# Four batches of a four-layer transformer stack: from a loop over pairs in step to one program ordered by a list scheduler

## The chip, the cores and the metric

The kernel runs on one core of a Trainium2 chip. The core has five engines that run their own instruction lists and meet at semaphores: TensorE (PE in the rows) for matrix products, VectorE (DVE), ScalarE (ACT), GpSimd (POOL), and SyncE (SP), which here issues DMAs. TensorE writes to PSUM, eight banks of 128 partitions by 512 float32. The metric is device time in microseconds (us).

## The reference

Four layers run one after another on x of shape (4, 256, 256), four batches that do not depend on each other. Everything is float32.

```
x-layer (layers 0 and 3):  q = LN(x) Wq / 8;  k, v = ctx Wkv;  16 heads of 64
    x += tanh(ga) * softmax(q k^T, masked) v Wo
    x += tanh(gf) * gelu(LN(x) W1) W2              # 256 -> 1024 -> 256
layer 1:  x += self attention, causal, 16 heads of 16, rotary, two experts by token (qkv and dense each twice)
          x += cross attention to ctx, 16 heads of 8
          x += two-expert gated MLP: silu(h Wg) * (h Wu) Wd, 256 -> 688 -> 256
layer 2:  m = ctx Wmem;  c = softmax(x m^T / 16) m;  g = sigmoid([x, c] Wgate + b);  x = RMS(x + g c)
```

## The kernel before

The program is a loop of two passes (`ITERS`), and a pass takes two batches, the slots s = 0 and 1, through all four layers in step: both slots do a stage before either goes on to the next. The body is written out in full; only the pass is a loop. `schedule()` writes two lists by hand, one that TensorE follows (`matrix_order`) and one that VectorE, ScalarE and GpSimd follow (`vector_order`). A step is named by (kind, phase, s, i); phases 0 and 4 are the attentions of the x-layers, 6 and 10 their feed-forwards, 1 and 2 self and cross attention, 5 the MLP, 3 the fusion of layer 2.

An x attention goes head by head: `scores` on TensorE for two heads side by side (64 rows each), mask and maximum on VectorE (`masked`, `negmax`), exponentials with row sums on ScalarE (`probs`), division on VectorE (`divide`), four transposes on TensorE (`probsT`) and their copy on ScalarE, then `values` for four heads. Self and cross attention go in groups of four heads, 32 rows of the array each: `scores` only for the row maximum, which VectorE writes next to the queries; `again` transposes queries and maxima; `flipped` gives transposed scores, of which ScalarE takes exponentials straight into `probsT`; `values` multiplies by the values and by ones.

PSUM banks come from rings by kind (`RINGS`): five banks for scores of an x attention, two for its transposes, one for values, three shared by the rest, seven for self and cross attention. A step waits until its bank's last reader is done (`wait_free`). Weights sit in SBUF; w_kv, w_q, w_o are shared by layers 0 and 3, and the feed-forward's, the MLP's and the next feed-forward's weights take turns in one region. SP's queue loads each when the last slot has filled the bank of the step that used the region last. At the end of a pass SP stores both outputs, waits until all engines have come to an end (`engines_done`), clears the semaphores and opens the next pass (`iteration_open`).

## Time and profile before

| what | us |
|---|---|
| median of three runs (1073.22 to 1078.67) | 1078.39 |
| profiled execution | 1073.67 |
| its span, first to last instruction | 1071.5 |
| TensorE busy | 959.2 (90%) |
| VectorE busy | 477.1 (45%) |
| ScalarE busy | 426.2 (40%) |
| GpSimd busy | 38.9 (4%) |
| mean granted TensorE clock, of full speed | 0.944 |

Busy time is the time in which at least one instruction of the engine runs. TensorE's instructions overlap and their ends are modelled, so a busy TensorE is not one at its peak; the spacing of starts says more. A float32 product counts as two instructions in the profile. The granted clock is 1.00 at 2.4 GHz and 0.50 at 1.2 GHz; a number between is a mean over time. Idle time of an engine is given with what ended it, after an arrow.

### The profile page before, as it was taken

Reading aid. Unit: us, or ns where it says so; the run is one execution under the profiler, and the core shown is the slowest. Engines: PE = TensorE matmul, PEld = TensorE weight load, DVE = VectorE, ACT = ScalarE, POOL = GpSimd, SP = SyncE. Lnnn points to the kernel's source line nnn. Section 1 sums busy time; section 2 is a strip of 40 time slices with the busy share of each in tenths; the row PEclk is TensorE's granted clock in tenths of the full one; section 3 lists DMA queues with packets and bytes.
Section 4 is the critical chain, followed back from the end, with each engine's and each line's share of the span. In section 5 each row is a group of like instructions: output and inputs, shape, how many; then the busy total and the mean of one; then the engine's idle time right before and its main releaser. Section 6 shows DMA issues by size and latency. Waiting matters only on the chain.

```text
span 1071.5 us, 16795 instructions
## 1 busy us (share of the span) xinstructions
PE 959.2 (90%) x6224; PEld 701.2 (65%) x6224; DVE 477.1 (45%) x1821; ACT 426.2 (40%) x1102; POOL 38.9 (4%) x62
## 2 busy tenths in 40 slices
PE   4998998979969989898978989988799799898998
PEld 3765885655548767667846658756655587676677
DVE  2198235653433214593123952447343331148920
ACT  2597212322330024793245953034223200448921
POOL 3001100000000001000000100000000000010000
PEclk9999999896789999999989999989867999999999
DMA  7310313000000020000322003400000000200022
GB/s 230 113 43 1 118 43 117 2 2 1 1 2 1 1 79 1 1 2 1 118 64 80 2 1 118 144 16 2 1 1 1 1 1 1 79 0 2 1 67 81
DMA packets 25396, 41.14 MB, mean 38 GB/s; under 512 B 2496, under 2 KB 18960, under 8 KB 25312
## 3 DMA queue, kind: packets, MB, share of 16 engines
q1 hardware_dynamic: 22656, 33.25, 9.1%
q10 hardware_dynamic: 1744, 3.28, 1.0%
q0 software_dynamic: 912, 3.51, 1.0%
q8 instruction: 52, 0.85, 0.3%
q14 instruction: 32, 0.26, 0.1%
HBM read 38.98 MB, written 1.05 MB: 37 GB/s over the span
## 4 chain that ended last, share of the span: by engine, by line
PE 65%; DVE 22%; issue 6%; ACT 4%; ACTq 1%; POOL 1%; DMA 1%; SPq 0%; POOLq 0%; DVEq 0%
PE bank L777 33%; PE bank L793 10%; DVE masked L1234 9%; PE bank L766 7%; DVE probs L1255 5%; PE bank L648 4%; PE bank L802 4%; PE bank L689 3%; PE bank L753 2%; DVE qT L1265 1%; DVE h L1272 1%; DVE rsum L1247 1%; ACT probsT L1064 1%; ACT probs L1046 1%; PE bank L716 1%
## 5 line engine op out<-in xcount | busy, mean ns | idle before, releaser
L1046 ACT ACTIVATE probs<-masked,negmax 128x256 f32<-128x256 f32 x256 | 127.2, 500 | 14.7 <-DVE negmax L1234 14.2
L1234 DVE CUSTOM_DVE_ANT_0 masked<-bank,media 128x256 f32<-128x256 f32 x256 | 97.2, 419 | 67.0 <-PE bank L648 64.5
L1064 ACT ACTIVATE probsT<-bank 128x512 f32<-128x512 f32 (+1 forms) x128 | 59.3, 550 | 123.5 <-PE bank L689 73.8
L716 PE MATMUL bank<-ident,probs 128*128 128x128 f32 x528 | 81.3, 285 | 27.7 <-ACT probsT L953 18.0
L716 PEld LDWEIGHTS bank<-ident,probs 128*128 128x128 f32 x528 | 56.0, 141 | 62.7 <-ACT probsT L953 31.3
L777 PE MATMUL bank<-hT,w_gu 128*128 128x256 f32 (+1 forms) x384 | 84.7, 380 | 3.5 <-DVE hT L1210 3.5
L1255 DVE TENSOR_SCALAR probs<-probs,rsum 128x256 f32<-128x256 f32 x256 | 82.1, 363 | 4.6
L953 ACT ACTIVATE probsT<-bank 128x512 f32<-128x512 f32 x132 | 75.9, 581 | 12.7 <-PE bank L716 12.7
L777 PEld LDWEIGHTS bank<-hT,w_gu 128*128 128x128 f32 (+1 forms) x384 | 67.9, 179 | 19.3 <-DVE hT L1210 4.0
L648 PE MATMUL bank<-kT,qT 64*128 64x256 f32 x512 | 71.5, 400 | 0.0
L753 PE MATMUL bank<-probsT,v 128*64 128x256 f32 x512 | 64.8, 397 | 3.6 <-ACT probsT L953 3.6
L1241 DVE TENSOR_REDUCE qc_tmp<-bank 128x2 f32<-128x512 f32 x64 | 39.8, 685 | 56.1 <-PE bank L648 56.1
L1295 DVE SCALAR_TENSOR_TENSOR x<-bank,gates,x 128x512 f32<-128x512 f32 x16 | 12.0, 751 | 117.6 <-PE bank L793 117.5
L777 PE MATMUL bank<-hT,w_q 128*128 128x256 f32 x256 | 57.2, 381 | 5.2 <-ACT hT L986 5.2
L777 PEld LDWEIGHTS bank<-hT,w_q 128*128 128x128 f32 x256 | 48.0, 190 | 14.1 <-ACT hT L986 7.8
L793 PE MATMUL bank<-w_o,qT 128*128 128x256 f32 x256 | 57.0, 381 | 0.0
L777 PE MATMUL bank<-hT,w 128*128 128x256 f32 x256 | 56.9, 379 | 0.0
L793 PE MATMUL bank<-w,g_act 128*128 128x256 f32 x256 | 56.4, 380 | 0.0
L648 PEld LDWEIGHTS bank<-kT,qT 64*128 64x128 f32 x512 | 45.9, 186 | 13.2 <-issue 10.1
L986 ACT ACTIVATE hT<-bank,gains 128x256 f32<-128x256 f32 x40 | 19.6, 543 | 85.1 <-PE bank L802 85.1
L793 PEld LDWEIGHTS bank<-w_o,qT 128*128 128x128 f32 x256 | 48.0, 190 | 7.7 <-issue 1.5
L793 PEld LDWEIGHTS bank<-w,g_act 128*128 128x128 f32 x256 | 48.3, 190 | 6.7
(154 smaller groups left out, 1419.7 us busy)
## 6 DMA issues: line engine op xcount, KB each, us to landing
w<-L_W SPq DMA_DIRECT2D x8, 1024.0 KB, 6.3
w_kv<-L_Wkv SPq DMA_DIRECT2D x8, 512.0 KB, 4.7
w_q<-L_Wq SPq DMA_DIRECT2D x4, 1024.0 KB, 7.5
w_o<-L_Wo SPq DMA_DIRECT2D x4, 1024.0 KB, 10.2
w_gu<-L_v_gate SPq DMA_DIRECT2D x2, 688.0 KB, 4.4
w_gu<-L_l_gate SPq DMA_DIRECT2D x2, 688.0 KB, 5.7
w_gu<-L_v_up SPq DMA_DIRECT2D x2, 688.0 KB, 6.9
w_gu<-L_l_up SPq DMA_DIRECT2D x2, 688.0 KB, 8.1
```

The costliest lines, as they stand in the source:

```text
L648: last = mm(bank_of(key)[:, t * T:t * T + n], q[r:r + rows, j, tok(t)], k[r:r + rows, j, 0:n], start=True, stop=True, tile_position=(r, 0))
L716: last = tr(PT[:, at:at + P], probs[:, m % PROBS, t, k * P:(k + 1) * P], ident[:, :])
L753: last = mm(O[XD * (a % 2):XD * (a % 2) + XD, T * (a // 2):T * (a // 2) + T], v[s][:, k, hd * XD:(hd + 1) * XD], pt[:, k * T:(k + 1) * T], ...
L766: last = mm(O[32 * a:32 * a + 32, at + q0:at + T], columns, pt[:, k * T:k * T + T - q0], start=first and k == 0 and at == 0, stop=final an ...
L777: last = mm(bank_of(key)[0:rows, cols], stationary, moving, start=(n == 0), stop=(n == len(terms) - 1))
L793: last = mm(bank_of(key)[:, wide(t)], tiles[:, k, tok(t)], weights, start=(n == 0), stop=(n == len(terms) - 1))
L802: last = tr(bank_of(key)[:, n * P:(n + 1) * P], tile, ident[:, :])
L953: return nc.scalar.activation(dst, src, ACT.Copy, scale=scale)
L1046: last = nc.scalar.activation(probs[:, m % PROBS, t, :], scores, ACT.Exp, bias=negmax[:, m % SMALL, t:t + 1], scale=sign, accum_out=sums[: ...
L1064: nc.scalar.activation(probsT[:, n % PTS, 0:cols], src[:, 0:cols], ACT.Exp, scale=sign).then_inc(free, 1)
L1234: last = nc.vector.tensor_tensor_reduce(out=masked[:, buf, t, 0:cols], in0=bank_of(step)[:, t * T:t * T + cols], in1=mask, scale=1.0, scal ...
L1255: last = ts(p_t, p_t, rsum[:, m % SMALL, t:t + 1], None, ALU.mult)
```

## The change

The loop is gone. All four batches stand in one program, b = 0 to 3, batch b in slot b mod 2, so that at most two are in work; a batch's steps are no longer tied to the other slot's. `streams(b)` gives each batch's TensorE steps as lists that keep their own order, `needs(st)` what a step depends on (with 9 us for a weight load), `WORK` a planned length on each engine. `schedule()` goes through them once when the program is built: each time it takes the step that can start first; on TensorE, among those within 0.04 us, attention goes ahead of the rest, then the lower batch. It writes an order of its own for TensorE, VectorE, ScalarE and GpSimd. A step takes whichever of the eight banks comes free first. The copy of an x attention's transposed probabilities goes to ScalarE or VectorE, whichever has less planned: 40 of 128 go to VectorE.

`out`, `ff2` and `down` are cut into parts between which other steps may stand (`PARTS`). SP loads x, context and masks by batch, stores a batch when it is done and loads the next one's x into its place. The loads of layer 0 at the end of the last pass are gone, and w_ckv moves from ScalarE's queue to SP's. The rotary tables' set-up stands among the steps. `probs` has five buffers where it had six.

```diff
-ITERS = B // SLOTS
+ROUNDS = B // SLOTS
...
-RINGS = {"scores": (0, 5), "probsT": (5, 2), "values": (7, 1), "others": (5, 3), "flips": (0, 7)}
+PROBS, PTS, SMALL, MASKED = 5, 8, 8, 2
+PHASES = {0: "x", 1: "self", 2: "cross", 4: "x"}
 
 TOGETHER = {"x": 2, "self": 4, "cross": 4}
-PROBS, PTS, SMALL, MASKED = 6, 8, 8, 2
-LAG_D, LAG_T, LAG_O = 2, 5, 7
-PHASES = {0: "x", 1: "self", 2: "cross", 3: "mem", 4: "x"}
+
+PARTS = {("out", 0): 4, ("out", 4): 4, ("out", 1): 2, ("out", 2): 1, ("ff2", 6): 4, ("ff2", 10): 4, ("down", 5): 4}
+
...
+WORK = {
...
+    ("scores", "cross"): [("PE", .85), ("DVE", .56)],
...
+def streams(b):
+
+    def r(kind, phase, n, first=0, by=1):
+        return [(kind, phase, b, i) for i in range(first, n, by)]
+    main = r("ctxT", 0, 1) + r("kproj", 0, 2) + r("hT", 0, 1) + r("kproj", 0, 4, 2)
+    for i in range(4):
+        main += r("qproj", 0, i + 1, i) + r("vproj", 0, i + 1, i)
+    main += r("out", 0, 4) + r("hT", 6, 1) + r("ff1", 6, 4) + r("ff2", 6, 4) + r("hT", 1, 1)
+    main += r("qk", 1, 1) + r("v", 1, 2) + r("stackT", 1, 2) + r("qk", 1, 2, 1) + r("stackT", 1, 4, 2)
+    main += r("out", 1, 2) + r("hT", 2, 1) + r("cq", 2, 1) + r("stackT", 2, 4, 2)
+    main += r("out", 2, 1) + r("hT", 5, 1) + r("gateup", 5, MT) + r("down", 5, 4)
+    main += r("hT", 3, 1) + r("mscores", 3, 1) + r("mprobsT", 3, 1) + r("mvalues", 3, 1) + r("mctxT", 3, 1) + r("mgate", 3, 1)
+    main += r("hT", 4, 1) + r("qproj", 4, 4) + r("out", 4, 4) + r("hT", 10, 1) + r("ff1", 10, 4) + r("ff2", 10, 4)
...
+        lists.append(r("rot", 1, 1))
+    for phase in PHASES:
+        lists += [r("scores", phase, H, 0, TOGETHER[PHASES[phase]]), r("values", phase, 4)]
+        lists += [r("probsT", phase, H)] if PHASES[phase] == "x" else [r("again", phase, 4), r("flipped", phase, H, 0, 4)]
...
+ATT = {"values": 0, "probsT": 1, "again": 1, "flipped": 1, "scores": 2}
+
+
+SLACK, HELD = .04, 6
+
+
+def rank(st):
+    return (st[0] in ATT, st[2], ATT.get(st[0], 3))
...
 def schedule():
 
-
...
+    lists = [[b, steps, 0] for b in range(B) for steps in streams(b)]
+    waiting = [st for b in range(B) for st in vector_only(b)]
+    free = {"PE": 0.0, "DVE": 0.0, "ACT": 12.0, "POOL": 0.0}
...
+    while True:
+        choices = []
+
+        got = []
+        gone = [released(h) for h in holder]
+        for entry in lists:
+            b, steps, at = entry
+            if at == len(steps):
...
+                best = sorted((g, n) for n, g in enumerate(gone) if g is not None)[:banks]
+                if len(best) < banks:
...
+            t0 = min(g[0] for g in got)
+            t, entry, st, best = min((g for g in got if g[0] <= t0 + SLACK), key=lambda g: rank(g[2]))
+            choices.append((t, 0, "PE", (entry, st, best)))
...
+                to = w[1][0]
+                if to == "any":
+                    load = {q: max(free[q], t) + sum(work(s)[g][1] if work(s)[g][0] != "any" else .5 for s, g, _ in queue[q]) for q in ("ACT", "DVE")}
+                    to = min(load, key=load.get)
+                    if to == "DVE":
+                        by_dve.add(st)
+                queue[to].append((st, 1, ended[st, 0] + TO_VECTOR))
...
-            with sp.Fori(0, ITERS) as it:
-
-                sp.wait_ge(x_free, it * (16 * SLOTS) + 16 * SLOTS)
-                load_x(it * SLOTS)
...
-
-                    wait_drained(sp, ("ff2", 10, s, 0))
-                    sp.dma_start(out[it * SLOTS + s].rearrange("(t p) d -> p t d", p=P), x[s][:, :, :]).then_inc(x_free, 16)
-
-                sp.wait_ge(engines_done, 4)
-                sp.sem_clear(range(per_iteration[0], per_iteration[-1] + 1))
-                sp.sem_inc(iteration_open, 1)
...
+                last = r == ROUNDS - 1
+
+                wait_filled(sp, ("qproj", 0, c, 3))
+                wait_filled(sp, ("vproj", 0, c, 3))
+                load_kvq(3)
+                wait_filled(sp, ("out", 0, c, 0))
+                load_o(3)
+                wait_filled(sp, ("ff2", 6, c, 0))
+                load_mlp()
+                wait_filled(sp, ("down", 5, c, 0))
+                load_ff(3)
+                if not last:
+                    wait_filled(sp, ("qproj", 4, c, 3))
+                    wait_filled(sp, ("vproj", 4, c, 3))
+                    load_kvq(0)
+                    wait_filled(sp, ("hT", 10, b, 0))
+                    load_ctx(b + SLOTS)
+                    load_masks(b + SLOTS)
+                store(b)
+                if not last:
+                    sp.wait_ge(stored[0], 16 * (r + 1))
+                    load_x(b + SLOTS)
+                    wait_filled(sp, ("out", 4, c, 0))
+                    load_o(0)
+                    wait_filled(sp, ("hT", 10, c, 0))
+                    load_ctx(c + SLOTS)
+                    load_masks(c + SLOTS)
+                    wait_filled(sp, ("ff2", 10, c, 0))
+                    load_ff(0)
+                store(c)
+                if not last:
+                    sp.wait_ge(stored[1], 16 * (r + 1))
+                    load_x(c + SLOTS)
+
...
-            with pe.Fori(0, ITERS) as it:
-                for step in matrix_order:
...
-                pe.drain().then_inc(engines_done, 1)
-
-                pe.wait_ge(iteration_open, it + 1)
+            for step in matrix_order:
+                kind, phase, b, i = step
+                s = b % SLOTS
+                if kind == "rot":
...
+                elif kind == "probsT":
+                    n = head_no[phase, b, i]
+                    if n >= PTS:
+
+                        dve.wait_ge(values_done, readers_no(n - PTS))
+                    wait_filled(dve, step)
+                    copy(probsT[:, n % PTS, :], bank_of(step)[:, :]).then_inc(drained[unit[step][0]], 1)
```

Three places in the orders. Numbers behind names are SBUF tensors: of the first slot qT_84, kT_85, qc_90, kc_91, vc_93, h_79, x_78, of the second qT_102, kT_103, qc_108, kc_109, vc_111, h_97; hT and ctxT are hT_80, ctxT_81 and hT_98 before, hT_81, ctxT_82 and hT_99 after. One row here is a run of like products, x with their count.

TensorE in cross attention, before: the second slot's scores (kc_109 with qc_108), values (vc) and flipped scores follow each other.

```order
L648 MATMUL bank<-kc_109,qc_108 128x256 x8
L766 MATMUL bank<-probsT,vc_93 32x256 x8
L766 MATMUL bank<-probsT,ones 32x256 x8
L689 MATMUL bank<-qc_108,kc_109 128x256 x8
L802 MATMUL bank<-ident,qc_tmp_130 128x128 x2
L648 MATMUL bank<-kc_109,qc_108 128x256 x8
L766 MATMUL bank<-probsT,vc_111 32x256 x8
L766 MATMUL bank<-probsT,ones 32x256 x8
L689 MATMUL bank<-qc_108,kc_109 128x256 x8
L802 MATMUL bank<-ident,qc_tmp_130 128x128 x2
```

The same place after, where the second slot (batch 1) is in cross attention and the first (batch 0) in its MLP.

```order
L1016 MATMUL bank<-ident,h_79 128x128 x4
L1016 MATMUL bank<-ident,qc_tmp_132 128x128 x2
L898 MATMUL bank<-kc_109,qc_108 128x256 x8
L1016 MATMUL bank<-ident,qc_tmp_132 128x128 x2
L993 MATMUL bank<-hT_81,w_gu 128x256 x40
L993 MATMUL bank<-hT_81,w_gu 48x256 x8
L993 MATMUL bank<-ctxT_82,w_memT 128x256 x2
L1016 MATMUL bank<-ident,qc_tmp_132 128x128 x2
L922 MATMUL bank<-qc_108,kc_109 128x256 x8
L1007 MATMUL bank<-w_down,acts_95 128x256 x24
L982 MATMUL bank<-probsT,vc_111 32x256 x8
L982 MATMUL bank<-probsT,ones 32x256 x8
```

Between the scores of batch 1's groups and the flipped scores that depend on them now stand batch 0's gate-and-up (w_gu, 40 + 8 products) and, behind the flipped scores, its down projection (24).

TensorE at the seam between batches, before: the feed-forward of both slots (w_52 and w_53 are its weights), then the loop's branch.

```order
L777 MATMUL bank<-hT_80,w_52 128x256 x8
L802 MATMUL bank<-ident,h_97 128x128 x4
L777 MATMUL bank<-hT_80,w_52 128x256 x8
L777 MATMUL bank<-hT_98,w_52 128x256 x16
L793 MATMUL bank<-w_53,g_act_87 128x256 x16
L793 MATMUL bank<-w_53,g_act_105 128x256 x16
L947 REGISTER_ALU
L805 REGISTER_ALU
L805 COMPARE_AND_BRANCH
```

After, where batch 0 ends in the first slot and batch 2 begins there, while the second slot has batch 1 in its last x attention.

```order
L970 MATMUL bank<-probsT,v_104 64x256 x8
L993 MATMUL bank<-hT_81,w_52 128x256 x16
L1016 MATMUL bank<-ident,h_79 128x128 x2
L943 MATMUL bank<-ident,probs 128x128 x8
L1007 MATMUL bank<-w_53,g_act_87 128x256 x16
L993 MATMUL bank<-ctxT_82,w_kv 128x256 x4
L898 MATMUL bank<-kT_103,qT_102 128x256 x12
L943 MATMUL bank<-ident,probs 128x128 x4
L1016 MATMUL bank<-ident,h_79 128x128 x4
L993 MATMUL bank<-ctxT_82,w_kv 128x256 x4
```

The feed-forward of batch 0 is followed by batch 2's first key products (w_kv), with scores and transposes of batch 1 around them; the transposes of h_79 are of batch 2's context (x2), then of its normalized x (x4).

ScalarE around a feed-forward, before, at the end of an x attention.

```order
L953 ACTIVATE probsT<-bank 128x512
L1046 ACTIVATE probs,sums<-masked,negmax 128x256 x2
L953 ACTIVATE probsT<-bank 128x512 x5
L986 ACTIVATE hT_80<-bank,gains 128x256 x2
L1001 ACT_TABLE_LOAD
L1001 ACTIVATE g_act_87<-bank 128x512 x2
L986 ACTIVATE hT_98<-bank,gains 128x256 x2
L1001 ACTIVATE g_act_87<-bank 128x512 x2
L1001 ACTIVATE g_act_105<-bank 128x512 x4
```

After, where batch 2 is in its first feed-forward (g_act_87) while batch 3 is in x attention.

```order
L1177 ACTIVATE probsT<-bank 128x512
L1268 ACTIVATE probs,sums<-masked,negmax 128x256 x2
L1177 ACTIVATE probsT<-bank 128x512
L1208 ACTIVATE hT_81<-bank,gains 128x256 x2
L1268 ACTIVATE probs,sums<-masked,negmax 128x256 x4
L1177 ACTIVATE probsT<-bank 128x512
L1231 ACT_TABLE_LOAD
L1231 ACTIVATE g_act_87<-bank 128x512 x4
L1268 ACT_TABLE_LOAD
L1268 ACTIVATE probs,sums<-masked,negmax 128x256 x4
L1177 ACTIVATE probsT<-bank 128x512 x3
L1268 ACTIVATE probs,sums<-masked,negmax 128x256 x8
```

The four gelus of the feed-forward now stand between exponentials of the other batch, with a table load on each side; before there is one ahead of them. In all ScalarE's order has 32 table loads; before it has one ahead of the loop and eight in its body.

## Rows read from the trace of the kernel before

**Rows 1.** Page, busy time by engine, share of the span, instructions.
```profile
PE 959.2 (90%) x6224; PEld 701.2 (65%) x6224; DVE 477.1 (45%) x1821; ACT 426.2 (40%) x1102; POOL 38.9 (4%) x62
```

**Rows 2.** Windows by stage, then pass 2: length, busy PE, PEld, DVE, ACT, POOL, clock, DMA.
```profile
15.60:49.30 33.70, 31.31 (x122) 23.60 (x122) 5.78 (x19) 17.38 (x30) 8.91 (x14) 1.00 0.43 148
49.30:109.00 59.70, 51.89 (x386) 34.40 (x385) 50.17 (x231) 48.74 (x161) 2.75 (x5) 0.97 0.10 37
109.00:186.60 77.60, 74.40 (x370) 58.26 (x368) 29.06 (x118) 17.57 (x35) 4.59 (x6) 1.00 0.27 96
186.60:231.90 45.30, 40.36 (x538) 28.10 (x539) 26.85 (x125) 15.18 (x40) 0.00 (x0) 0.89 0.01 2
231.90:250.00 18.10, 12.83 (x78) 10.11 (x76) 8.50 (x26) 3.96 (x8) 1.38 (x2) 0.84 0.00 1
250.00:311.30 61.30, 56.40 (x514) 30.94 (x514) 21.36 (x32) 18.84 (x40) 0.00 (x0) 0.71 0.01 1
311.30:438.50 127.20, 117.73 (x530) 93.19 (x532) 39.74 (x109) 33.04 (x63) 4.13 (x6) 1.00 0.05 17
438.50:494.50 56.00, 49.38 (x383) 33.08 (x379) 48.57 (x231) 49.47 (x162) 0.00 (x0) 1.00 0.01 1
494.50:544.20 49.70, 42.77 (x201) 37.06 (x201) 7.51 (x19) 9.23 (x14) 1.38 (x2) 0.97 0.24 80
544.20:1071.50 527.30, 479.11 (x3108) 349.97 (x3108) 237.38 (x907) 211.27 (x550) 15.60 (x23) 0.94 0.09 32
```

**Rows 3.** Timeline of TensorE in an x attention: start, length, instruction, count.
```profile
479.87 1.09 PE L716 MATMUL bank<-ident,probs 128*128 128x128 f32 x8
480.90 1.13 PE L648 MATMUL bank<-kT,qT 64*128 64x256 f32 x8
481.96 0.66 PE L716 MATMUL bank<-ident,probs 128*128 128x128 f32 x4
482.55 1.95 PE L753 MATMUL bank<-probsT,v 128*64 128x256 f32 x16
484.43 1.09 PE L716 MATMUL bank<-ident,probs 128*128 128x128 f32 x8
```

**Rows 4.** Timeline of TensorE in self attention, one group of four heads to the next.
```profile
204.76 1.40 PE L648 MATMUL bank<-ks,qs 16*128 16x128 f32 x16
...
208.41 0.61 PE L699 MATMUL bank<-ident_half,causal_half 128*128 128x256 bf16 x4
208.85 0.38 PE L802 MATMUL bank<-ident,q_tok 128*128 128x128 f32 x2
209.16 1.20 PE L648 MATMUL bank<-ks,qs 16*128 16x128 f32 x15
```

**Rows 5.** Timeline in cross attention: a group on TensorE, and ScalarE's exponentials.
```profile
262.62 1.99 PE L648 MATMUL bank<-kc,qc 8*128 8x256 f32 x16
264.56 1.73 PE L766 MATMUL bank<-probsT,vc 128*32 128x256 f32 x16
...
271.43 0.92 PE L766 MATMUL bank<-probsT,vc 128*32 128x256 f32 x8
...
262.35 2.06 ACT L1064 ACTIVATE probsT<-bank 128x512 f32<-128x512 f32 x4 [5.95 <-PE bank L689]
```

**Rows 6.** Timeline of TensorE: last stage, the loop's seam, and the last product.
```profile
494.46 12.35 PE L793 MATMUL bank<-w_o,qT 128*128 128x256 f32 x56
...
508.82 3.62 PE L777 MATMUL bank<-hT,w 128*128 128x256 f32 x16
...
544.20 1.11 PE L802 MATMUL bank<-ident,h 128*128 128x128 f32 x4 [6.73 <-issue]
...
1052.53 13.98 PE L793 MATMUL bank<-w,g_act 128*128 128x256 f32 x64
```

**Rows 7.** Chain of waits in the first 20 us: start, length, what.
```profile
7.83 6.23 ACTq L964
```

**Rows 8.** Groups of ScalarE, by form: a table load.
```profile
L1046 ACT ACT_TABLE_LOAD x4 | 5.1, 1283 | 0.1
```

1812 lines of the change are left out of this document (992 added, 820 removed).

## The prediction

> **What bounds the kernel now.** Read the busy line of the page first [rows 1]. TensorE is busy 959.2 us of 1071.5, the others under 480; so TensorE bounds the program, and 112.3 us of plain idling is what better order could win at most, if every busy microsecond had to be paid. Whether it must be paid the windows tell [rows 2], one row for each stage of the first pass, with the granted clock in the third column from the end; the last row is the whole second pass, whose TensorE time (479.11 us) repeats the first. Four kinds of stage show.
>
> First, dense stages (109 to 186.6 and 311.3 to 438.5): TensorE 74.40 of 77.60 and 117.73 of 127.20, clock 1.00. Second, the two cross-layer attentions ("x attention" below, 49.3 to 109 and 438.5 to 494.5): VectorE 50.17 of 59.70 and ScalarE 48.74, with TensorE at 51.89, so three engines pass each head round and none is full. Third, the small cross attention of layer 1, 8 columns a head (250 to 311.3): TensorE "busy" 56.40 of 61.30, but clock 0.71, VectorE 21.36 and ScalarE 18.84. Its timeline [rows 5] shows why busy is not work there: one group of four heads takes 6.87 us (264.56 to 271.43), and while ScalarE runs its 2.06 us of exponentials, TensorE sits inside a scores step of 1.99 us, which is charged as busy. The granted clock goes between its two levels (1.2 and 2.4 GHz) in this stage. Fourth, seams: 6.73 us of idle TensorE at the loop's end [rows 6], and 15.6 us ahead of the first stage.
>
> **What the same work costs on a full TensorE.** I price each stage by TensorE spacing, start to start, where it does not wait.
> - Dense stages: their busy time, 31.31 + 74.40 + 117.73 + 42.77 = 266.2 us a pass, and 12.83 for the step between self and cross attention (231.9 to 250) [rows 2].
> - x attention: at 479.87 the steps follow without a wait [rows 3]. Transposes of two heads take 1.03 (479.87 to 480.90), a pair's scores 1.06 (480.90 to 481.96), values of four heads 1.88 (482.55 to 484.43). Four heads: 2 x 1.03 + 2 x 1.06 + 1.88 = 6.06, so 1.515 a head, 48.5 for 32 heads, 97.0 a pass, where 115.7 stand now.
> - Self attention: a group without a wait takes 4.40 (204.76 to 209.16) [rows 4]; 8 groups are 35.2, where 45.3 stand.
> - Cross attention is never seen without waits. Above, its bound is the 6.87 it takes now. From below: it runs the four steps of the self group without the mask (208.41 to 208.85, 0.44), with 256 columns where self has 256 and 128 in turn, so 4/3 of the columns; the transposes (208.85 to 209.16, 0.31) are the same. (4.40 - 0.44 - 0.31) x 4/3 + 0.31 = 5.2. With no gap between steps it would be 3.8: a plain product takes 12.35/56 = 0.22 [rows 6], four run side by side, so 16 are 0.88, four steps 3.5, and 0.31. I take 5.2, since it comes from the nearest neighbour at full clock: 41.6 for 8 groups, where 61.3 stand.
>
> A pass needs 266.2 + 12.8 + 97.0 + 35.2 + 41.6 = 452.8 us, two passes 905.6, against 1055.9 for the same windows.
>
> The Trainium skill (Perfetto Trace Analysis, Identifying the Most-Contended Engine) says that matmul busy share is no measure of distance from the limit, and that weight-load busy time is better. The page of this profile has 701.2 us of weight loads. With what stands around the stages (below), matmul busy would put the least time at 1000, weight loads at 743. The cross group's rows agree that busy overstates; that weight loads are nearer to the limit no row shows.
>
> **What the change does to it, part by part.**
> - *Two batches at different stages.* Where the old order has nothing but cross attention, the new one puts 48 products of the other batch's gate-and-up between a group's scores and the rest of it (first place shown with the change). While ScalarE and VectorE work on a group, TensorE has that to do. I count all of the 150.3 us (1055.9 - 905.6) as won, and add back what has no cover:
>  - the first 16 heads: the projections of both batches stand ahead of them, so nothing is left to fill with. They go at the old pace, 59.70/32 = 1.87 a head against 1.515: +5.7. The last 7 heads of batch 3 have no dense work behind them either: 56.00/32 = 1.75, +1.6.
>  - the last norm: out of batch 3 to its feed-forward has no partner. The old program shows that step's length from slot 0's out, 32 of 56 products from 494.46 in 12.35, so over at 501.5, to its first feed-forward product at 508.82 [rows 6]: 7.3, of which 0.5 is transposing: +6.8.
>  - the end: from the last product to the last store, 1071.5 - (1052.53 + 13.98) = 5.0, as now [rows 6].
> - *No loop.* The 6.73 us at the seam go; they are in the windows' difference. In their place batch 2 waits in SP's queue: store of batch 0, then its landing, then the load of x, then statistics and norm. TensorE has the first key products of batch 2 and three score pairs of batch 1 there (second place shown). I take +6 for the two seams of this kind (batch 2 and batch 3), between 0 and 13.5 (twice the old one). SP's queue is in fixed order, so a late store holds the weight loads behind it; the weights behind it are first needed 25 TensorE rows later or more, which hides them.
> - *Start.* ScalarE is stuck in a DMA issue from 7.83 for 6.23 us [rows 7] and copies only then. That issue moves to SP's queue and the rotary set-up goes behind the first transposes on TensorE, but ahead of the first key product, so VectorE's set-up chain still counts. I take 13.6 for 15.6, between 8 and 15.6.
> - *Tables.* ScalarE's order has 32 table loads (third place shown), the old one 9, of which 8 run twice, so 17. 15 x 1.283 = 19.2 us more on ScalarE [rows 8], covered where ScalarE waits anyway (426.2 of 1071.5 busy); uncovered it would be +19.
> - *Copies to VectorE.* 40 of the 128 probability copies go to VectorE. That takes 40 copies from ScalarE in the stages where it has 48.74 us of work in 59.70, and gives VectorE (50.17) as many. Where two x attentions meet, 64 heads at 1.57 us of VectorE are 100 us, beside 97 of TensorE for the heads and, along its order, more than 100 of products of other stages, so it has room there. I cost it at 0.
> - *Any bank.* It removes the wait in which scores stand behind exponentials; this is inside 6.87 to 5.2.
>
> The Trainium skill (TensorEngine Tiling (Array Packing), Key Properties) says that a change of tiling mode drains TensorE, which speaks against mixing row-tiled heads with full products. Counted along both orders there are 2 x 154 changes of mode before and 271 after, so the rule asks for no extra term; what gaps there are stand inside the 4.40 and the 1.515.
>
> **The sum.** 905.6 + 13.6 (start) + 7.3 (heads alone) + 6.8 (last norm) + 5.0 (end) + 6 (seams) = 944.3. Outside the span the profiled execution has 1073.67 - 1071.5 = 2.2. So 946.5, against its 1073.67: -12%. The median of the runs shown is 1078.39, 0.4% over the profiled execution, which is about what one run can differ; I count 0.5% as no change.
>
> **The rivals.**
> - *Deeper gain.* The spacing that I price still holds gaps between kinds of step. If full products next to them fill these, a head costs 0.43 (transposes, 1.09 less 0.66 [rows 3]) + 0.44 (scores, 8 x 0.22/2 a pair) + 0.47, 1.34: -22 for 128; cross at 3.8, -22; self, at 0.66 for each of four steps, 0.44 and 0.31, 3.4: -16. Time 886. For it: plain products of the dense stages follow each other at 0.22. Against: the gaps appear in each tiled stage, also where nothing waits.
> - *Busy is paid.* Nothing inside TensorE's busy time comes back; only its 112.3 us of idling go, less the leftovers: 959.2 + 13.6 + 7.3 + 6.8 + 5.0 + 6 + 2.2 = 1000. For it: x attention, where I take only 3 us off 52 of busy time. Against: the cross group.
> - *The clock stays low.* The new order puts batch 0's cross groups next to batch 1's self groups, with few full products between. If the clock stays at its lower level there, cross keeps 6.87 a group (16 x 1.67 = +27) and self loses what 0.89 says (0.11 x 70.4 = +8): 981. For it: 0.71 now. Against: the stage falls in clock while TensorE waits, and rises again in dense work (1.00 in the dense rows that hold no seam).
> - *Slower.* Every engine's queue now holds an order written for planned times; a wait at the head holds everything behind it. TensorE's order has 575 runs of like products, the old program runs 608 and idles 112.3/608 = 0.18 us at each. From (1073.67 - 946.5)/575 = 0.22 us a run beyond the sum the change loses; at 0.3 it is 1119. For it: chains of scores, maximum, copy and exponentials now interlock with another batch's. Against: fewer runs than before, and a partner for nearly every one.
> - *Nothing overlaps.* The order lists already exclude this.
>
> **How the numbers follow.** Forecast (915 to 972) 0.48; deeper gain 0.18; busy is paid 0.16; low clock 0.11; slower 0.05; no difference 0.02. The predicted time is the forecast's sum, 946. The range runs from the deeper gain to just past busy is paid, 886 to 1004, which leaves out the slower case and the outer ends. All but two of the cases are faster: 0.93, same 0.02, slower 0.05.
>
> **What would show it.** TensorE's busy time falls below 959, to between 880 and 930, with idle under 60; mean clock above 0.944, at 0.97 or more; no 6.7 us gap in the middle; cross groups with gate-and-up between them and a spacing, less the products, near 5; x attention stretches with more TensorE in them than heads alone. Wrong would be: TensorE waiting over 100 us, waits on SP's loads at the second round, or a clock under 0.8 over a longer stretch than before.

## The result, and the profile after

| | us |
|---|---|
| median of four runs (1040.16 to 1044.83) | 1041.14 |
| the kernel before, beside it (1073.22 to 1078.67) | 1076.04 |
| ratio, with its 95% interval | 0.968 (0.964 to 0.972) |
| profiled execution; its span | 1044.83; 1042.9 |

The change made the kernel 3.2% faster, where 12% were forecast, with 886 as the least and 1004 as the most. The rows that follow are of the profile after. First its page: span, busy times, TensorE's granted clock in tenths by 40 slices, and the engines' shares of the chain that ended last.

```profile
span 1042.9 us, 16740 instructions
...
PE 941.3 (90%) x6224; PEld 705.2 (68%) x6224; DVE 505.6 (48%) x1867; ACT 433.0 (42%) x1077; POOL 39.0 (4%) x60
...
PEclk9999999996899899989899999999697999998999
...
PE 78%; DVE 8%; issue 7%; ACT 3%; DMA 3%; SPq 1%; POOL 0%; POOLq 0%; ACTq 0%; DVEq 0%
```

TensorE's busy time fell from 959.2 [rows 1] to 941.3, and its idle time from 112.3 to 101.6. The clock falls lowest in each round where layer 1's cross attention stands (slice 10 is 235 to 261, slice 29 is 730 to 756), as before. The chain of work is on TensorE to 78%, but "busy" there includes products at half clock.

Six stretches of it (columns as in [rows 2]; the third from the end is the granted clock):

```profile
0.00:29.00 29.00, 3.19 (x13) 2.42 (x13) 5.03 (x20) 2.03 (x4) 9.16 (x18) 1.00 0.93 328
170.00:290.00 120.00, 112.92 (x1066) 77.70 (x1069) 61.98 (x204) 38.48 (x86) 2.75 (x4) 0.86 0.11 37
290.00:340.00 50.00, 49.91 (x282) 38.11 (x275) 12.69 (x29) 14.52 (x29) 0.00 (x0) 0.98 0.00 1
496.00:510.00 14.00, 9.28 (x49) 7.31 (x48) 10.91 (x51) 10.46 (x31) 0.69 (x1) 0.76 0.12 38
556.00:580.00 24.00, 18.02 (x111) 14.45 (x110) 11.37 (x43) 12.29 (x34) 0.69 (x1) 0.97 0.33 111
700.00:820.00 120.00, 113.48 (x961) 77.38 (x960) 59.03 (x171) 34.53 (x74) 2.07 (x3) 0.83 0.01 1
```

Three things are seen. The first 29 us hold 3.19 us of TensorE's work. The stretches where self and cross attention of two batches meet (170 to 290, 700 to 820) are full, 112.92 and 113.48 of 120, but at 0.86 and 0.83 of the clock, and the dense stretch between (290 to 340) at 0.98. The seams of batch 2 (496 to 510) and batch 3 (556 to 580) leave 4.7 and 6.0 us idle.

What TensorE waits for (total us, times, longest):

```profile
PE bank L1016 <- DVE h L1415: 19.9, 7, 5.8
PE bank L943 <- DVE probs L1469: 11.8, 11, 2.7
PE bank L1028 <- DMA rot_tab<-const_rot: 11.7, 1, 11.7
PE bank L1016 <- DMA h<-ctx: 7.6, 1, 7.6
PE bank L1016 <- DMA ident<-const_ident: 6.6, 1, 6.6
```

The normalised rows `h` (19.9 us, 7 times, up to 5.8) and the normalised probabilities (11.8) are new at the head of this list; three waits of the start make up 25.9.

The misses add up. The forecast's 944.3 us were 13.6 of start, 905.6 of TensorE's need, and 25.1 of leftovers that idle (7.3, 6.8, 5.0, 6). The span's 1042.9 are 29.1 of start (to the end of the rotary products, 27.19 + 1.94), 938.0 of TensorE's busy time after that (941.3 less 3.3), and 75.8 of idling after it (101.6 less 25.8). So the 98.6 us between them are **15.5 of start, 32.4 of busy time and 50.7 of waits**. (Part of the 7.3 for heads without a partner is busy time and not idling, so the last two are sharp only to a few us.) The experiments take these one by one.

### The profile page after: what moved, and what is told of

It is laid out like the page before. It is cut to its first block, busy times and chain, and to the rows that moved or that the text cites. A ratio compares the mean times of both kernels' runs of the same rounds, so it can differ in the third digit from the quotient of the medians.

```text
span 1042.9 us, 16740 instructions
## 1 busy us (share of the span) xinstructions
PE 941.3 (90%) x6224; PEld 705.2 (68%) x6224; DVE 505.6 (48%) x1867; ACT 433.0 (42%) x1077; POOL 39.0 (4%) x60
## 4 chain that ended last, share of the span: by engine, by line
PE 78%; DVE 8%; issue 7%; ACT 3%; DMA 3%; SPq 1%; POOL 0%; POOLq 0%; ACTq 0%; DVEq 0%
PE bank L993 32%; PE bank L1007 16%; PE bank L898 7%; PE bank L982 5%; PE bank L943 4%; PE bank L1016 4%; PE bank L970 4%; PE bank L922 3%; DVE masked L1451 2%; DMA rot_tab<-const_rot 2%; ACT probs L1268 1%; DVE probs L1469 1%; DMA out<-x 1%; DVE stats L1351 1%; ACT probsT L1286 1%
## 5 line engine op out<-in xcount | busy, mean ns | idle before, releaser
L1451 DVE CUSTOM_DVE_ANT_0 masked<-bank,media 128x256 f32<-128x256 f32 x256 | 95.1, 420 | 50.7 <-PE bank L898 38.3
L943 PE MATMUL bank<-ident,probs 128*128 128x128 f32 x512 | 69.0, 279 | 14.2 <-DVE probs L1469 11.8
L1177 ACT ACTIVATE probsT<-bank 128x512 f32<-128x512 f32 x88 | 48.9, 590 | 75.2 <-PE bank L943 75.0
L898 PE MATMUL bank<-kT,qT 64*128 64x256 f32 x512 | 68.3, 393 | 1.0 <-ACT probsT L1177 0.8
L993 PE MATMUL bank<-hT,w_q 128*128 128x256 f32 x256 | 67.1, 419 | 2.2 <-ACT hT L1208 2.2
L993 PEld LDWEIGHTS bank<-hT,w_q 128*128 128x128 f32 x256 | 54.4, 215 | 16.9 <-issue 5.7
L970 PE MATMUL bank<-probsT,v 128*64 128x256 f32 x512 | 62.1, 385 | 3.5 <-ACT probsT L1177 2.5
L993 PE MATMUL bank<-hT,w 128*128 128x256 f32 x256 | 60.5, 397 | 1.2 <-ACT hT L1208 1.1
L993 PEld LDWEIGHTS bank<-hT,w 128*128 128x128 f32 x256 | 50.3, 199 | 10.6 <-issue 1.7
L898 PEld LDWEIGHTS bank<-kT,qT 64*128 64x128 f32 x512 | 47.2, 186 | 14.8 <-issue 8.5
L1016 PE MATMUL bank<-ident,h 128*128 128x128 f32 x120 | 23.8, 327 | 34.0 <-DVE h L1415 19.9
L1320 POOL TENSOR_TENSOR rstd<-ms,half 128x2 f32<-128x2 f32 x32 | 22.1, 690 | 843.0 <-DVE ms L1358 572.0
```

The lines of the kernel that those rows point to most:

```text
L898: last = mm(bank_of(key)[:, t * T:t * T + n], q[r:r + rows, j, tok(t)], k[r:r + rows, j, 0:n], start=True, stop=True, tile_position=(r, 0))
L943: last = tr(bank_of(key)[:, at:at + P], probs[:, m % PROBS, t, k * P:(k + 1) * P], ident[:, :])
L970: last = mm(O[XD * (a % 2):XD * (a % 2) + XD, T * (a // 2):T * (a // 2) + T], v[s][:, k, hd * XD:(hd + 1) * XD], pt[:, k * T:(k + 1) * T], ...
L993: last = mm(bank_of(key)[0:rows, cols], stationary, moving, start=(n == 0), stop=(n == len(terms) - 1))
L1016: last = tr(bank_of(key)[:, n * P:(n + 1) * P], tile, ident[:, :])
L1177: return nc.scalar.activation(dst, src, ACT.Copy, scale=scale)
```

## The experiments

Each was timed beside the kernel before; medians of four runs. The changed kernel's own is 1041.14, ratio 0.968.

### The start

```profile
14.81 0.69 PE L1016 MATMUL bank<-ident,h 128*128 128x128 f32 x2 [7.56 <-DMA h<-ctx]
27.19 1.94 PE L1028 MATMUL bank<-rot_tab,onehot 128*128 128x64 f32 x8 [11.70 <-DMA rot_tab<-const_rot]
28.92 3.65 PE L993 MATMUL bank<-ctxT,w_kv 128*128 128x256 f32 x8
...
34.58 1.89 PE L993 MATMUL bank<-hT,w_q 128*128 128x256 f32 x8
```

These are TensorE's first rows after (in brackets the idle time and what ended it). In the order, the rotary products stand third; their table was issued 14th on SyncE's queue and took 18.1 us to land, so the first key product stands at 28.92 and the first query product at 34.58.

**Loads in another order.** In SyncE's list, shortened to what is loaded:

```
 load_ctx(0); ident
+load_ctx(1); pos; iota; rot_tab; gates
 load_x(0); gains; load_masks(0)
-load_ctx(1)
 load_x(1); load_masks(1)
-gates; pos; iota; rot_tab
```

> SyncE issues the context of batch 1, the positions, iota, the rotary table and the gates ahead of x, gains and masks; nothing else is changed. Theory A: the rotary table landed at 27.1 us because 13 issues and 5 MB of other loads stood ahead of it or beside it, and the rotary products are third in TensorE's queue, so all is late by it. Then the first key product stands at 17 to 19 us (29.1 in the changed kernel, 17.7 in the kernel before) and the time falls by 10 to 12, to about 1030. Rival: the start only moves slack; x, gains and masks now come later and the first statistics and scores wait for these instead, so that less than 3 us come back (1038 to 1041).

Measured: 1039.08, ratio 0.962 (0.957 to 0.967). Between the two: the first key product came at 22.82 and the first query product at 28.81, 5.8 us earlier. The time lies in the rival's range and its interval overlaps the changed kernel's, so no gain in time is shown. VectorE's rows show why no more came:

```profile
17.32 0.30 DVE L1380 TENSOR_SCALAR media<-media_raw 128x256 f32<-128x256 uint8 x1 [17.32 <-DMA expert_raw<-expert_mask]
...
20.32 0.62 DVE L1393 TENSOR_SCALAR onehot<-pos_n,iota 128x256 f32<-128x256 f32 x2
```

With the table there, the rotary products wait for VectorE's one-hot rows, which stand in its list behind the masks, and the masks landed only at 17.3.

**The rotary step late.** The loads of positions and table stay last; the identity matrix, the gates and the second context go ahead of what stood before them; and the scheduler gets earliest times for three kinds of step:

```
-FIRST = {"ctxT": 2.5, "stats": 3.5, ...
+FIRST = {"pos": 30.0, "rot": 40.0, "masks": 16.0, "ctxT": 2.5, "stats": 3.5, ...
```

> The start again: gates are loaded third, positions, iota and the rotary table last, and the scheduler gets earliest times (positions 30, masks 16, rotary products 40 us) so that VectorE starts with the statistics and TensorE runs the rotary products behind the projections of both batches. Theory A: the start is late by queue places, first the table's load, then (seen in the run before, where the first key product still stood at 22.8) VectorE's mask work ahead of the positions; with both out of the way the first key product stands at 11 to 15 us and the time falls by 12 to 17 from 1041, to 1024 to 1029. Rival: the loads of x, gains and weights are what is late, and the first query products wait for them; then the key products move and the time falls by less than 8.

Measured: 1039.45 (1031.11 to 1039.84), ratio 0.964 (0.958 to 0.971). The rival was right in kind: the first key product moved by 14.5 us, to 14.45, but the first query product only by 8.5, to 26.05. The median is only 1.7 lower. The profiled execution ran at a mean clock of 0.934, where the changed kernel had 0.941, and the one execution of 1031.11 at 0.943; that may be where the rest of the 8.5 went, which isn't shown. The chain of work in the first 36 us of this run (start, length, what):

```profile
1.64 9.83 DMA w_q<-L_Wq
...
20.12 0.72 POOL rstd L1320
...
21.73 1.12 PE bank L1016 x4
```

GpSimd waits for the query weights to land, issues eleven loads, and only then (20.12) raises the variance to its power, for which the first norm and TensorE's transposes at 21.73 wait.

**GpSimd's powers first.** This was tried last, on the fastest version so far ("rules + buffer", 956.72, below):

```
-pool.wait_ge(wq_loaded, 16)
-pool.dma_start(ones[:, :, :], ...)
...
 for at, step in enumerate(order["POOL"]):
+    if at == 2:
+        pool.wait_ge(wq_loaded, 16)
+        pool.dma_start(ones[:, :, :], ...)
...
```

> The run of 957 with GpSimd's two powers of the first statistics ahead of its eleven loads (and of the wait for the query weights that stood ahead of these); the rest is as there. Theory A: GpSimd, whose power stands at 19.9 us while the variances are there at 13.6 and 17.5, holds the first norm and so the first query products at 25.4; with the powers first these stand at 19 to 22 and the time falls by 3 to 6, to 951 to 954. Rival: x of batch 1 lands at 16 us and VectorE takes both statistics before the first norm, so nothing but a microsecond is to be had, and the late loads of GpSimd now hold the first self attention: 956 or more.

Measured: 950.94, ratio 0.886 (0.882 to 0.889), 5.8 us under the version without it. TensorE's rows:

```profile
13.85 3.38 PE L993 MATMUL bank<-ctxT,w_kv 128*128 128x256 f32 x8
...
20.22 1.89 PE L993 MATMUL bank<-hT,w_q 128*128 128x256 f32 x8
```

The first query product stands at 20.22 instead of 25.86 (34.58 in the changed kernel). So the start was a chain over the queues of SyncE, VectorE and GpSimd, each of which showed itself only when the one before it was out of the way.

### The seam of batch 3

SyncE's issues after (its queue takes them in order):

```profile
563.47 0.38 SPq L782 DMA_DIRECT2D w<-L_W  x1
563.89 0.47 SPq L783 DMA_DIRECT2D w<-L_W  x1
564.40 0.58 SPq L809 DMA_DIRECT2D out<-x  x1
572.53 0.37 SPq L799 DMA_DIRECT2D x<-x  x1
```

The store of batch 1 stands behind 2 MB of weights and takes 8.1 us, to the issue of the next x at 572.53. The edit puts it ahead of them (lines joined and shortened):

```
-wait_filled(sp, ("ff2", 10, c, 0)); load_ff(0)
 store(c)
 if not last: sp.wait_ge(stored[1], ...); load_x(c + SLOTS)
+             wait_filled(sp, ("ff2", 10, c, 0)); load_ff(0)
```

> At the round's end SyncE stores batch 1 and loads x of batch 3 first, and the 2 MB of feed-forward weights after that; nothing else is changed. Theory A: the store took 8.1 us beside the weights where one alone takes 2.1, VectorE's statistics stood at the head of its queue for x, and TensorE idled 5.3 us between 570 and 578. Then the store lands some 6 us earlier, the waits of 1.3, 1.5 and 2.5 us there shrink to under 1 in all, and the time falls by 4 to 6, to about 1036. Rival: the statistics step is early in the plan for other reasons, and heads that can't run any faster fill the place; then under 2 us.

Measured: 1036.91, ratio 0.962 (0.957 to 0.966), 4.2 us by the medians, in theory A's range, though the intervals of the two ratios overlap by a little. The store now takes 2.1 us:

```profile
566.14 0.39 SPq L809 DMA_DIRECT2D out<-x  x1
568.26 0.38 SPq L799 DMA_DIRECT2D x<-x  x1
```

Of TensorE's three waits there (1.29, 1.54 and 2.49 us) only the last went. The other two, for the heads of the batch beside it, stayed at 1.29 and 1.55, where under 1 in all was expected.

> The late rotary step together with the store ahead of the weights at the round's end. Theory A: both gains are at different places and add up: 5 to 7 us under the late rotary step alone, about 1019 to 1023. Rival: one hides the other, since the program is bound elsewhere in the first round: within 3 us of the better of the two alone.

Measured with both edits: 1029.97, ratio 0.959 (0.953 to 0.964). That is 6.9 under the seam's edit alone and 11.2 under the changed kernel, so neither hides the other. It is more than the 1.7 and 4.2 of the two alone, and 7 to 11 us short of what was expected; the late rotary step's runs spread from 1031 to 1040, so how the 11.2 divide isn't shown. The runs "order", "rules" and "rules + buffer" below start from this kernel.

### The clock

The same step, 16 cross scores products (`kc`, `qc`), at two places of the kernel after, and two windows of it:

```profile
239.15 0.41 PE L1016 MATMUL bank<-ident,q_tok 128*128 128x128 f32 x2 [0.74 <-DVE q_tok L1451]
239.49 2.34 PE L898 MATMUL bank<-kc,qc 8*128 8x256 f32 x16
...
242.37 2.61 PE L898 MATMUL bank<-kc,qc 8*128 8x256 f32 x16
...
276.77 1.15 PE L898 MATMUL bank<-kc,qc 8*128 8x256 f32 x16 [0.94 <-ACT qc L1177]
```

```profile
244.00:248.00 4.00, 4.00 (x28) 2.37 (x21) 2.84 (x5) 0.38 (x1) 0.00 (x0) 0.50 0.00 0
300.00:304.00 4.00, 4.00 (x20) 3.52 (x19) 1.19 (x3) 0.38 (x1) 0.00 (x0) 1.00 0.01 4
```

At 242.37 the step takes 2.61 us, at 276.77 it takes 1.15. From 244 to 248 TensorE is busy 4.00 us of 4.00, and the granted clock is 0.50 (1.2 GHz); in gate-and-up, as busy, it is 1.00. So here the clock stays low without any idling: the engine has only small tiled products to do then. It fell between 240 and 242 (0.65 there), and the row at 239.15 shows a wait of 0.74 us shortly before; from there on TensorE was busy throughout. The second round looks the same: a wait of 0.79 at 734.88, then a clock of 0.50 from 736 on. By the mean clock, 2 x (1 - 0.941) x 1042.9, TensorE spent some 123 us in all at the lower level, and the kernel before, at 0.944, some 120 (estimates from the two clocks). The change moved this time and did not shorten it. Whether it costs time was tried by adding work, one plain product ahead of a step, whose result is overwritten:

```
+if t == 0 and a == 0 and kind != "x":
+    mm(bank_of(key)[:, 0:T], w_gate[:, 0, 0:P], w_gate[:, 0, 0:T], start=True, stop=True)
```

> One plain product of 128 rows by 128 by 256 columns (0.44 us at full clock) is added ahead of each scores step of self and cross attention and each flipped step of cross attention, 48 in all, 21 us of added work, whose result is overwritten. Theory A (clock): the granted clock is 0.50 from 240 to 256, 280 to 292, 736 to 760 and 784 to 796 because TensorE there only has small tiled products; full products keep it up. Then these stretches shrink by up to 35 us, less the 21 that are added: 1025 to 1041, mean clock 0.96 or more, and cross scores of 16 products at 1.3 us instead of 2.6. Rival (waits): the clock is a mere companion of steps that wait for the vector engines, or single products don't hold it up; then the time rises by the added work, to 1055 to 1062, with the clock as now at 0.94.

Measured: 1052.13 (1046.48 to 1058.03), ratio 0.977 (0.972 to 0.983), clock 0.957: undecided. The clock rose from 0.66 to 0.91 between 276 and 296, but not in the longer stretch at 240. So three products were put ahead of each cross step there:

> Added work again (results overwritten): three plain products ahead of each cross scores step and each flipped cross step, but in batches 0 and 2 alone, where the clock was 0.50 for 16 and for 24 us; 48 products, 21 us. The run with one product per step cost 2 us in its profiled execution and 10 in the median, not 21, and lifted the clock in the cross groups of batches 1 and 3 only. Theory A (a full clock gives back what it takes): between the first cross scores of batch 0 and its last the clock rises over 0.8, cross scores step at 1.3 instead of 2.4 us, and the time ends at 1038 to 1050. Rival: in these stretches waits and gaps hold the clock down whatever is added; clock as before, 1058 or more.

Measured: 1042.91, ratio 0.969 (0.962 to 0.975). Theory A. The rows and the window of that run, where those of the changed kernel had 2.61 us and a clock of 0.67:

```profile
240.29 1.15 PE L901 MATMUL bank<-kc,qc 8*128 8x256 f32 x16
...
241.64 1.46 PE L893 MATMUL bank<-w_gate 128*128 128x256 f32 x6
243.03 1.15 PE L901 MATMUL bank<-kc,qc 8*128 8x256 f32 x16
```

```profile
236.00:262.00 26.00, 24.84 (x243) 16.78 (x245) 15.19 (x37) 7.69 (x17) 0.00 (x0) 0.93 0.01 1
```

And its page, span 1042.2:

```profile
PE 940.7 (90%) x6320; PEld 708.1 (68%) x6320; DVE 505.9 (49%) x1867; ACT 433.3 (42%) x1077; POOL 39.1 (4%) x60
```

Three added products take 1.4 to 1.5 us, so 16 times three are some 23 us of work, and the median rose by 1.8 (the interval of the ratio is 7 us to either side). The added products did not merely fill waits: TensorE idles 101.5 us there (1042.2 less 940.7) and 101.6 in the changed kernel, and its busy time is 0.6 lower with 96 instructions more. The low clock in these stretches of both rounds thus costs about 21 us, an estimate from these numbers, or two thirds of the 32.4.

### The waits: what the order itself holds

**Copies to ScalarE alone**, on the changed kernel:

```
-("probsT", "x"): [("PE", .48), ("any", .55)],
+("probsT", "x"): [("PE", .48), ("ACT", .55)],
```

> All 128 copies of transposed probabilities go to ScalarE, as in the kernel before, where 40 were given to VectorE; the list scheduler then orders anew. Theory A (the 40 cost nothing or little, as predicted): without them ScalarE has 23 us more, in stretches where it is as full as VectorE, and the time stays within 5 us of 1041. Rival 1: they were a cost, since VectorE's normalising waits behind them (TensorE waited 11.8 us for normalised probabilities): 1025 to 1033. Rival 2: they were a gain of 10 us or more, as ScalarE is what x attention waits for without them: over 1051.

Measured: 1054.60, ratio 0.978 (0.973 to 0.982). Rival 2: the 40 copies on VectorE are worth 13.5 us.

**Banks set apart**, on the changed kernel:

```
-best = sorted((g, n) for n, g in enumerate(gone) if g is not None)[:banks]
+best = sorted((g, n) for n, g in enumerate(gone) if g is not None and (n < 6) == (kind in ATT))[:banks]
```

> The changed kernel with one part undone: no longer any free bank for any step, but six banks for the steps of attention (scores, flipped, transposed, values) and two for the dense steps; ordered anew. By its own table the order ends at 1015.8 instead of 982.1. Theory A (any free bank carries a third of the gain): 1068 to 1085, so nearly the time of the kernel before. Rival: banks are not what heads wait for, vector engines and the clock are: within 10 us of 1041.

Measured: 1085.24, ratio 1.011 (1.004 to 1.018), 0.2 past theory A's range; the rival is out. With the banks split six to two the rest of the change gains nothing on the kernel before. Other splits, its own rings among them, were not tried.

Both times go the way of what the kernel's own table of costs (`WORK`) adds up to. By that table TensorE has 850.7 us of work, and the order of the changed kernel ends at 982.1: 131.4 us of idle TensorE are written into it. If these are the waits of the trace, other rules with the same table must gain by their planned idle time. Of TensorE's steps that could start within 0.04 us of each other, the one with the smaller `rank` goes first. What stands ahead of the prediction, that attention goes ahead of the rest, is the wrong way about: `st[0] in ATT` is false, and so smaller, for dense steps, and the changed kernel puts these first. The run "order" has both mendings and these rules:

```
-SLACK, HELD = .04, 6
+SLACK, HELD = .04, 5
 def rank(st):
-    return (st[0] in ATT, st[2], ATT.get(st[0], 3))
+    return (ATT.get(st[0], 3), st[2])
-URGENT = {..., "values": 1, ..., "scores": 2, "probsT": 2, ..., "flipped": 2, ...}
+URGENT = {"fuse": 0, "fused": 0, ..., "values": 2, ..., "scores": .5, "probsT": 2, ..., "flipped": 1.5, ...}
```

> As the run with both, with other rules in the list scheduler (five banks of scores instead of six, attention steps before dense ones, other urgencies on VectorE and ScalarE); the table of costs is the same. By this table TensorE works 850.7 us in every order; the order of the changed kernel ends at 982.1, 131 of it idle TensorE, and this one at 959.3. Theory A: most of the waits that the forecast missed are written into the order, not met by chance on the chip; then this order gains most of the 23 us over the run with both: 998 to 1008. Rival: the waits come from what the table doesn't know (the clock, DMA); then the shorter plan brings less than 8 us, over 1012.

"Rules + buffer" has both mendings, other rules, and one more buffer:

```
-PROBS, PTS, SMALL, MASKED = 5, 8, 8, 2
+PROBS, PTS, SMALL, MASKED = 6, 8, 8, 2
-ATT = {"values": 0, "probsT": 1, "again": 1, "flipped": 1, "scores": 2}
+ATT = {"values": 3, "probsT": 1, "again": 3, "flipped": 2, "scores": 2}
-SLACK, HELD = .04, 6
+SLACK, HELD = .04, 5
-    return (st[0] in ATT, st[2], ATT.get(st[0], 3))
+    return (st[0] not in ATT, st[2], ATT.get(st[0], 3))
-URGENT = {..., "values": 1, ..., "scores": 2, "probsT": 2, ..., "flipped": 2, "divide": 2.5}
+URGENT = {"fuse": 0, "fused": 0, ..., "values": 3, ..., "scores": 2, "probsT": 1.5, ..., "flipped": 1, "divide": .5}
-expert_raw = place("expert_raw", [P, SLOTS, T], I32)
+expert_raw = place("expert_raw", [P, SLOTS, T], I32, at=w_ff + 28 * KB)
```

> The run with both mendings, with a sixth buffer for probabilities (expert masks as loaded now share memory with the MLP weights) and other scheduler rules; the table of costs is untouched, and TensorE's work by it is 850.7 us as always. By the table the order ends at 916.3 instead of 982.8 (65.6 us of idle TensorE planned instead of 132). Theory A (the missed waits stand in the order): the order of 959.3 ran at 998, 38 over its plan; this one runs 38 to 55 over its own, 954 to 972. Rival: as planned idle goes, clock and unmodelled waits take its place one for one, so that TensorE's busy time of 924 us and the start stay as a floor: 980 or more.

The last two take it apart: the lines of `PROBS` and `expert_raw` alone on the changed kernel ("sixth buffer alone"), and the other lines alone on the kernel with both mendings ("rules").

> The changed kernel with a sixth buffer for probabilities alone (the loaded expert masks share memory with the MLP weights to make room), rules of the scheduler as in the changed kernel. By the table of costs the order ends at 971.8 instead of 982.1. Theory A (time follows planned idle): about 1025 to 1033. Rival (the buffer is what carried the run of 957, since normalised probabilities no longer wait for a place): under 1005.

> The run of 957 with five buffers for probabilities as in the changed kernel, so that against the run with both mendings only the scheduler's rules differ: attention steps go ahead of dense ones where both could start, at most five banks of scores are held instead of six, and other urgencies. By the table the order ends at 916.5. Theory A: the rules carry it, 955 to 968. Rival: without the sixth buffer less than half of the 73 us remains, over 993.

Measured, beside the end that the table gives; the first four lack both mendings of start and seam:

| kernel | end by its table | median | difference | ratio (95%) |
|---|---|---|---|---|
| banks set apart | 1015.8 | 1085.24 | 69.4 | 1.011 (1.004 to 1.018) |
| copies to ScalarE | 993.4 | 1054.60 | 61.2 | 0.978 (0.973 to 0.982) |
| as changed | 982.1 | 1041.14 | 59.0 | 0.968 (0.964 to 0.972) |
| sixth buffer alone | 971.8 | 1028.05 | 56.3 | 0.958 (0.954 to 0.961) |
| both mendings | 982.8 | 1029.97 | 47.2 | 0.959 (0.953 to 0.964) |
| both, "order" | 959.3 | 997.59 | 38.3 | 0.926 (0.919 to 0.932) |
| both, "rules" | 916.5 | 959.38 | 42.9 | 0.895 (0.893 to 0.897) |
| both, "rules + buffer" | 916.3 | 956.72 | 40.4 | 0.890 (0.885 to 0.895) |

Theory A held in each of the four; "order" came 0.4 us under its range. The sixth buffer gives 13 us with the old rules and 2.7 with the new: the rules carry it, and only as a set. With the edits put through `schedule()` one at a time, the order of 982.8 ends at 980.1 with the new `rank` alone, at 984.8 with `HELD`, 985.5 with `ATT` and 982.0 with `URGENT`; with any three of them it ends at 962.6 or later, with all four at 916.5. Only the whole set was timed. The kernel with the new rules (five buffers), its page and a stretch of TensorE where cross attention of batch 0 ends and batch 1's meets batch 0's MLP:

```profile
span 955.7 us, 16744 instructions
...
PE 899.5 (94%) x6224; PEld 675.1 (71%) x6224; DVE 499.0 (52%) x1859; ACT 436.8 (46%) x1089; POOL 38.9 (4%) x60
...
PEclk9999999989899999998999999998899999999998
```

```profile
231.41 1.99 PE L1007 MATMUL bank<-w_dense,hT 128*128 128x256 f32 x8
233.34 1.15 PE L922 MATMUL bank<-qc,kc 9*128 9x256 f32 x16
234.41 1.07 PE L982 MATMUL bank<-probsT,vc 128*32 128x256 f32 x16
...
236.28 0.44 PE L1016 MATMUL bank<-ident,qc_tmp 128*128 128x128 f32 x2
236.55 1.89 PE L1007 MATMUL bank<-w_dense,hT 128*128 128x256 f32 x8
238.38 1.15 PE L922 MATMUL bank<-qc,kc 9*128 9x256 f32 x16
...
264.58 1.15 PE L898 MATMUL bank<-kc,qc 8*128 8x256 f32 x16
265.66 0.44 PE L1016 MATMUL bank<-ident,qc_tmp 128*128 128x128 f32 x2
265.93 3.62 PE L993 MATMUL bank<-hT,w_gu 128*128 128x256 f32 x16
269.48 1.15 PE L922 MATMUL bank<-qc,kc 9*128 9x256 f32 x16
```

The changed kernel's gate-and-up of batch 0, in one piece:

```profile
294.08 21.12 PE L993 MATMUL bank<-hT,w_gu 128*128 128x256 f32 x96
```

Against both mendings alone (span 1027.9, busy 938.5, clock 0.940) the rules took 39.0 us off the busy time and 33.2 off the idle time. TensorE is busy 899.5 us with the same products, at a mean clock of 0.970, which is some 57 us at the lower level where the changed kernel had 123. So the table tells the time and not where it goes: it plans 66.3 us less idling, and the trace has 33.2 less, the rest being busy time that the table does not know.

The rows show where both come from. With the new rules dense products (`w_dense`, 231.41 and 236.55; gate-and-up `w_gu`, 265.93, eight products to a piece) stand between the steps of cross attention; the changed kernel runs all of batch 0's gate-and-up in one piece of 21.12 us, and before it, from 239 to 261, has no dense product at all. That spending the filler in one piece is what leaves TensorE waiting or at half clock elsewhere fits these rows and the set of rules; it was not tried by itself.

## Why the prediction was wrong

**The prices were right in sum.** Where steps follow each other in the kernel with the new rules, the spacing start to start is 0.93 to 1.06 for a pair's scores and 1.88 for four heads' values (forecast 1.06 and 1.88). A cross group takes 1.08 (264.58) + 0.27 (265.66) + 1.07 (233.34) + 1.87 (234.41 to 236.28) = 4.3 where the clock is full (forecast 5.2, least bound 3.8), but more than half of its scores steps still take 1.5 us or more. A need of 905.6 stands against 899.5 measured there, in which such misses cancel. Its 959, and 951 with the last mending, are the forecast's 946 within 1.5%, reached by an order that the change did not hold.

**The step that failed** is "I count all of the 150.3 us (1055.9 - 905.6) as won, and add back what has no cover". The step counts what a partner could cover as covered. That two batches are in flight says that there is other work; whether it stands where a wait is, only the order says. The forecast looked at two places of it, found a partner at one, and took that for all. The changed kernel idles 50.7 us more after its start than the leftovers allowed for. With other rules, same table, same products and same partners, 72.2 us of span went (1027.9 to 955.7).

**The start** was mis-sized: 13.6 forecast within 8 to 15.6, 29.1 measured, outside the bounds. The forecast took the removal of ScalarE's stuck issue [rows 7] as a gain and did not follow the loads that the change moved behind others: the rotary table, fifth in SyncE's list before, landed after 3.2 us there and after 18.1 here. It named the rotary step "ahead of the first key product" and went only by VectorE's chain.

**The seams** (+6, within 0 to 13.5) took 10.7 us of idling, inside the range. That "a late store holds the weight loads behind it" was the wrong way about: the weights held the store.

**The clock.** The rival "The clock stays low" was right in its mechanism: full products gave back some 21 us. That its +35 lies so near the 32.4 us of busy time over the forecast is in part luck, since the 32.4 holds whatever else made TensorE busy. The forecast's reason against it, that "the stage falls in clock while TensorE waits", is refuted for the time at the low level by the window with 4.00 us busy at 0.50, though a short wait stood ahead of the fall. The kernel before could have told this too. Of the group of 6.87 us [rows 5], in which the forecast saw a wait charged as busy, the values products took 3.36 (264.56 to 267.92), and these are its windows there:

```profile
264.56:266.01 1.45, 1.45 (x17) 0.83 (x20) 1.45 (x3) 0.13 (x1) 0.00 (x0) 0.59 0.00 0
266.01:267.92 1.91, 1.91 (x20) 0.73 (x12) 0.71 (x2) 0.00 (x0) 0.00 (x0) 0.50 0.00 0
```

At full clock the same products take 1.87 us, so 1.5 of the group's 6.87 went to the clock and not to a wait. "Busy is paid" is refuted by 899.5 us for the same products. The Trainium skill (Perfetto Trace Analysis, Identifying the Most-Contended Engine) says that matmul busy time is no measure of the limit; the 60 us between 959.2 and 899.5 agree. That weight-load time is the better one no run here shows.

**Smaller terms.** The last norm idles 4.8 us (6.8 forecast), the end takes 3.7 (5.0). The copies, costed at 0, are a gain without which the sum would have been 13.5 longer. Any free bank, priced inside 6.87 to 5.2 for a cross group (27 us for 16), is worth 44 against the split that was tried. What the added table loads cost was not tried alone. The least time by weight loads is 742 by the forecast's own terms (701.2 + 40.9), not 743, which changes nothing.

Of the signs named for a wrong forecast, two came, and the third in part. TensorE waited 101.6 us, and SyncE's queue was late at the second round. The clock stood at 0.50 without a break from 736 to 756, longer than any such run before (12 us, 248 to 260); its mean over such a stage was 0.71 (240 to 293), as before.

## What to carry to other kernels

Work that could fill a gap is not work that stands in it: where an order is written by a planner, add up the waits that its own table leaves in the order before counting any overlap as won; here each kernel ran 38 to 69 us over that sum, and sums ranked all but near neighbours rightly. Look whether filler stands in one lump or between the steps of the chains that need it, and change the planner's rules together: in the last set here no single rule moved the sum by more than 3 us, and the four together by 66. A load that is moved down a queue is paid at the step that stands first in an in-order engine, and behind each such step stands the next.

## What was unexpected of the hardware

The granted clock stayed at 0.50 while TensorE was busy throughout (4.00 of 4.00 us), on tiled products of 8 or 9 rows, and with three plain products ahead of each such step it was 0.93 over the stretch (0.67 without). The Trainium skill (TensorE: Matmul & The Clock Gate, HAM oscillation — how this bites in real kernels) tells of falls through idle gaps between bursts. The trace agrees in part: 0.74 us of idling stood shortly ahead of the fall, but a like wait of 0.68 us stood at the same place with the added products, where the clock stayed at 1.00 to 248, and the low clock itself had no gaps. And a 64 KB load took 18.1 us in a full start where it had taken 3.2, a 256 KB store 8.1 us behind 2 MB of weights where it takes 2.1 alone.
